# Adjacency layer and sliced attention in one kernel: half-unit tile steps, plain fp32 logits in two banks, and columns held over from row blocks 0 and 2

## The diff under test

- Row blocks 0 and 2 also turn the columns of the next row block (K+1) and hold them in a part of the store that is free then (`kept`); they are contracted after the degrees of K+1. The second reading has 52 units in place of 56.
- The logits of a tile are one fp32 product, in two banks by turns (`bank_c`, `acc[3]`), in place of three fp32r products of a high and a low part; the subtraction that made the low part is gone. The accumulators of the second reading go by three banks.
- The tile steps are listed by half units: TensorE does them after product 4 and after product 8 of a unit, VectorE and GpSimd after each piece.
- A tile is normalised by ScalarE (`Identity` with scale and bias) and no longer by VectorE; a small VectorE operation makes the bias.
- The stores of the slice weights to memory are issued by SyncE, no longer by GpSimd.
- The 17 weight transposes go beside the pieces of row blocks 0 and 1 (before: from row block 2 on) through `bank_d`, with four landing places; the diagonal of every row block is contracted in the next one; the preparation of `x` moves into its own row block; ones are added to a diagonal piece by one operation in place of eight; ScalarE's sums write their unused output to SBUF and no longer to PSUM.

```diff
-HELD = ()
+HELD = (0, 2)
+LEAD = 2
+WEIGHTS = 17
+W_FROM = 9
...
     for K in range(blocks):
-        skip = K + 1 if K in HELD else K
         last = K + 1 if K in HELD else K
-        sums = [("N", h, r, J) for J in range(skip + 1, blocks) for h in range(2) for r in range(2)]
+        sums = [("N", h, r, J) for J in range(last + 1, blocks) for h in range(2) for r in range(2)]
         below = [("C", h, J) for J in range(K) for h in range(2)]
         keep = [("H", h, K + 1) for h in range(2)] if K in HELD else []
-        row, diagonal = [], []
-        for item in sums[:2] + spread(below + keep, sums[2:]) + [("C", h, K) for h in range(2)]:
+        row, diagonal, held = [], [], []
+        for item in sums[:LEAD] + spread(keep + below, sums[LEAD:]) + [("C", h, K) for h in range(2)]:
...
+            order.free(u.buf_before)
+            if J < K:
+                order.waiting.append(u)
+                order.waiting += carried
+                carried = []
+            elif J == K:
+                diagonal.append(u)
+            while len(order.waiting) > 1:
+                order.contract()
         first.append(row)
...
+        order.degrees(K, weights)
+        if held_before:
+            order.waiting += held_before
+            while order.waiting:
+                order.contract()
+        carried = diagonal
+        held_before = held
     for f in range(2, 2 * blocks):
         I, h = block_of(f, blocks), f % 2
         start = I + 2 if I in HELD else I + 1
         for J in range(start, blocks):
-            u = Unit(I, h, J, J == start, J == blocks - 1, (f + 2) % 4)
+            u = Unit(I, h, J, J == start, J == blocks - 1, (f - 2) % 3)
...
-    STEP0 = 3
+    STEP0 = 4
     IN_STEP = TILES - TAIL
-    tile_steps = [[] for _ in range(U2)]
+    tile_steps = [[] for _ in range(2 * U2)]
     for k in range(IN_STEP):
-        tile_steps[STEP0 + k * (U2 - STEP0) // IN_STEP].append(k)
+        tile_steps[2 * STEP0 + k * 2 * (U2 - STEP0) // IN_STEP].append(k)
...
 # TensorE, a tile step
                 q = k - 1
                 if 0 <= q < TILES:
-                    if q >= 1:
-                        wait_step(pe, sm_done, "bias", q - 1)
-                    else:
-                        pe.wait_ge(c_copied, 1 + len(units))
-                    pe.wait_ge(xtl_done, q + 1)
-                    pe.matmul(bank_c[:, :], xnT_hi, W_log_hi[:, :], start=True, stop=False, skip_group_check=True)
-                    pe.matmul(bank_c[:, :], xnT_lo, W_log_hi[:, :], start=False, stop=False, skip_group_check=True)
-                    pe.matmul(bank_c[:, :], xnT_hi, W_log_lo[:, :], start=False, stop=True, skip_group_check=True)\
+                    if q >= 2:
+                        wait_step(pe, sm_done, "bias", q - 2)
+                    elif q == 1:
+
+                        pe.wait_ge(fin_sums, 2)
+                    pe.wait_ge(xtc_done, q + 1)
+                    pe.matmul(bank_l[q % 2][:, :], xnT[:, q % 2, :], W_log[:, :], start=True, stop=True)\
                         .then_inc(lg_done, 1)
...
 # TensorE, the second reading
             for i, (_, u, _) in enumerate(second_plan):
-                while True:
-                    o = next(order)
-                    if u.J == NB - 1 or o.J == o.K:
-                        wait_step(pe, deg_v, "scaled", NB - 1)
-                    contract(o)
-                    if o is u:
+                for _, v, w in order:
+                    matmul(v, w)
+                    if v is u and w == NW // 2 - 1:
+                        for k in tile_steps[2 * i]:
+                            slice_step(k)
+                    if v is u and w == NW - 1:
                         break
                 for f in range(FB):
                     if last_unit[f] + 1 == i:
                         finish(f)
-                for k in tile_steps[i]:
+                for k in tile_steps[2 * i + 1]:
                     slice_step(k)
...
 # ScalarE, a tile step
+            def normalised(q):
+                if q < TILES:
+                    act.wait_ge(shift_done, q // T4 + 1)
+                    if q >= XN:
+                        act.wait_ge(tt_done, q - XN + 1)
+                    act.activation(xn[:, q % XN, :], x1[:, q, :], ACT.Identity, scale=rstd[:, q:q + 1],
+                                   bias=shift[:, q:q + 1]).then_inc(xa_done, 1)
+
             def slice_step(k):
+                normalised(k + 1)
                 if 0 <= k < TILES:
                     act.wait_ge(xt_done, k + 1)
-                    if k >= 1:
-                        act.wait_ge(lg_done, k)
-                    act.activation(xnT_hi, bank_a[:, 0:P], ACT.Copy).then_inc(xtc_done, 1)
+                    if k >= 2:
+                        act.wait_ge(lg_done, k - 1)
+                    act.activation(xnT[:, k % 2, :], xT, ACT.Copy).then_inc(xtc_done, 1)
...
 # VectorE, a tile step
             def slice_logits(k):
-                if 0 <= k < TILES:
-                    dve.wait_ge(xtc_done, k + 1)
-                    dve.tensor_tensor(xnT_lo, bank_a[:, 0:P], xnT_hi, ALU.subtract).then_inc(xtl_done, 1)
...
             def slice_rows(k):
-                q = k + 1
-                if 0 <= q < TILES:
-                    dve.wait_ge(rstd_done, q // T4 + 1)
-                    if q >= XN:
-                        dve.wait_ge(tt_done, q - XN + 1)
-                    src, mean, inv = normed(q)
-                    dve.tensor_scalar(xn[:, q % XN, :], src, mean, inv, ALU.subtract, ALU.mult).then_inc(xa_done, 1)
...
 # GpSimd, a tile step; SyncE stores
                     wait_step(pool, sw_done, "weights", q)
-                    if q < LATE:
-                        pool.dma_start(sw_dram[q * P:(q + 1) * P, :], sw[:, q % 2, :]).then_inc(sw_out[q % 2], 16)
...
+            def store_sw(q):
+                wait_step(sp, sw_done, "weights", q)
+                sp.dma_start(sw_dram[q * P:(q + 1) * P, :], sw[:, q % 2, :]).then_inc(sw_out[q % 2], 16)
```

More of the change, by code:

```diff
@@ L91, in unit, with __init__, matmul, contract @@
     def unit(self, u):
-        pieces = [self.piece("C", u.K, u.h, r, u.J, u) for r in range(2)]
-        u.ready = pieces[-1].n + 1
-        return u, pieces
+        u.pieces = [self.piece("C", u.K, u.h, r, u.J, u) for r in range(2)]
+        u.ready = u.pieces[-1].n + 1
+        return u, u.pieces
+class TensorOrder:
+    def __init__(self):
+        self.items, self.waiting, self.m = [], [], 0
+    def matmul(self, u, w):
+        self.items.append(("matmul", u, w))
+        if w == NW - 1:
+            u.m = self.m
+            self.m += 1
+    def contract(self):
+        u = self.waiting.pop(0)
+        for w in range(NW):
+            self.matmul(u, w)
+    def free(self, u):
+        while u is not None and u.m is None:
+            self.contract()
+    def degrees(self, K, weights):
+        self.items.append(("degrees", K, weights))
 def plan_readings(blocks, ring):
-    first, second, order = [], [], []
+    first, second, order = [], [], TensorOrder()
     buf_user, seq = {}, 0
-    held = {}
+    carried = []
+    held_before = []
+    weights = 0
+    def take(u, buf):
+        u.buf = buf
+        u.buf_before = buf_user.get(buf)
+        buf_user[buf] = u
     for K in range(blocks):
-        skip = K + 1 if K in HELD else K
         last = K + 1 if K in HELD else K
-        sums = [("N", h, r, J) for J in range(skip + 1, blocks) for h in range(2) for r in range(2)]
+        sums = [("N", h, r, J) for J in range(last + 1, blocks) for h in range(2) for r in range(2)]
         below = [("C", h, J) for J in range(K) for h in range(2)]
         keep = [("H", h, K + 1) for h in range(2)] if K in HELD else []
-        row, diagonal = [], []
-        for item in sums[:2] + spread(below + keep, sums[2:]) + [("C", h, K) for h in range(2)]:
+        row, diagonal, held = [], [], []
+        for item in sums[:LEAD] + spread(keep + below, sums[LEAD:]) + [("C", h, K) for h in range(2)]:
+            if K <= 1:
+                while weights < WEIGHTS and W_FROM + 2 * weights < ring.n:
+                    order.items.append(("weight", weights, K - 1))
+                    weights += 1
             if item[0] == "N":
@@ L119, in plan_readings @@
             if kind == "H":
-                u.buf = ("held", h)
-                held.setdefault(K, []).append(u)
+                take(u, ("held", h))
+                held.append(u)
             else:
-                u.buf = ("turned", seq % TURNED)
+                take(u, ("turned", seq % TURNED))
                 seq += 1
-                if J == K:
-                    diagonal.append(u)
-                else:
-                    order.append(u)
-            u.buf_before = buf_user.get(u.buf)
-            buf_user[u.buf] = u
-        first.append(row)
[L132 to L143, removed]
+            order.free(u.buf_before)
+            if J < K:
+                order.waiting.append(u)
+                order.waiting += carried
```

(183 more changed lines are left out.)

241 lines of the change are left out of this document (125 added, 116 removed).

## The computation

```python
x = x + gnn(layernorm(x), adj, W)
x = x + ffn(layernorm(x), ...)

def gnn(x, adj, W):
    A_hat = adj + eye
    d = sum(A_hat, axis=1) ** -0.5
    return relu((d[:, None] * A_hat * d[None, :]) @ (x @ W.T))

def ffn(x):                                   # 8 heads, 64 slices
    xm = x @ W_x.T + b_x
    sw = softmax((xm @ W_slice.T + b_slice) / temp)   # 8192 x 8 x 64
    st = (fx^T sw) / (sum(sw) + 1e-5)
    ot = hydra(st)
    return (sw @ ot) @ out_w.T + out_b
```

## The kernel as it stood

| | before |
|---|---|
| median of 3 runs | 1656.52 us (1653.7 to 1657.01) |
| the profiled execution | 1655.15 us, span 1653.0 us |
| TensorE busy, mean granted clock | 1219.0 us (74%), 0.887 |
| VectorE busy | 1189.4 us (72%) |
| GpSimd busy | 946.2 us (57%) |
| ScalarE busy | 679.2 us (41%) |
| moved by DMA | 438.68 MB, 265 GB/s |
| chain that ended last | PE 38%, DVE 22%, DMA 22%, POOL 10%, issue 5% |

### Profiler output for the unedited kernel

How to read it: one execution, slowest core, us unless ns; L and a number is a source line. 1 busy time by engine, 2 the same in 40 slices (tenths; PEclk the granted TensorE clock), 3 DMA queues, 4 the chain that set the end, 5 groups by cost and what they waited for, 6 DMA issues and landing times.

```text
span 1653.0 us, 13935 instructions
## 1 busy us (share of the span) xinstructions
PE 1219.0 (74%) x3170; PEld 589.4 (36%) x3170; DVE 1189.4 (72%) x1702; ACT 679.2 (41%) x2897; POOL 946.2 (57%) x1266
## 2 busy tenths in 40 slices
PE   1005243477587598598899789898898989896698
PEld 1002021233233243343344344444444444442454
DVE  4566575766867888798699579786868768675644
ACT  2444444544544555455555013433333333335111
POOL 1022312434536465577487558999999899875001
PEclk9998667778799699799899899999999999998589
DMA  8999999999999999999799768887888788794455
GB/s 281 410 313 327 328 316 317 312 300 339 316 293 321 304 294 312 293 290 292 211 292 292 220 196 240 245 248 238 267 251 247 231 250 251 224 265 118 91 134 146
DMA packets 240435, 438.68 MB, mean 265 GB/s; under 512 B 88264, under 2 KB 138568, under 8 KB 240352
## 3 DMA queue, kind: packets, MB, share of 16 engines
q0 software_dynamic: 153472, 288.45, 59.5%
q1 hardware_dynamic: 86880, 149.35, 27.5%
HBM read 415.69 MB, written 20.97 MB: 264 GB/s over the span
## 4 chain that ended last, share of the span: by engine, by line
PE 38%; DVE 22%; DMA 22%; POOL 10%; issue 5%; ACT 2%; SPq 1%; DVEq 0%; ACTq 0%; POOLq 0%
PE acc L608 25%; DMA raw<-in_adj 22%; DVE turned L953 9%; POOL raw L1383 8%; PE acc L808 4%; DVE part_c L973 3%; PE bank_ab L695 3%; DVE part_n L959 2%; DVE raw L969 1%; DVE store L992 1%; ACT bank_ab L831 1%; PE bank_c L688 1%; PE bank_c L690 1%; PE bank_c L689 1%; DVE turned L1157 1%
## 5 line engine op out<-in xcount | busy, mean ns | idle before, releaser
L1383 POOL DMA_DIRECT2D raw<-in_adj x1024 | 726.4, 716 | 506.9 <-DVE part_n L959 232.3
L608 PE MATMUL acc<-turned,store 128*128 128x512 f32 x2048 | 942.4, 618 | 91.0 <-DVE turned L953 79.8
L953 DVE STREAM_TRANSPOSE turned<-raw 128x2048 f32<-128x2048 f32 x256 | 583.9, 2297 | 135.4 <-PE acc L608 128.9
L608 PEld LDWEIGHTS acc<-turned,store 128*128 128x128 f32 x2048 | 405.6, 200 | 605.7 <-issue 522.8
L831 ACT ACTIVATE bank_ab<-raw 128x256 f32<-128x256 f32 x576 | 213.9, 371 | 266.6 <-DMA raw<-in_adj 183.2
L885 ACT ACTIVATE turned<-turned,neg_mx 128x64 f32<-128x64 f32 x512 | 170.6, 336 | 190.0 <-POOL turned L1429 189.6
L973 DVE TENSOR_REDUCE part_c<-raw 128x3 f32<-128x768 f32 x144 | 135.6, 942 | 92.4 <-DMA raw<-in_adj 91.3
L959 DVE TENSOR_REDUCE part_n<-raw 128x1 f32<-128x1024 f32 x112 | 132.2, 1208 | 76.5 <-DMA raw<-in_adj 76.5
L825 ACT ACTIVATE bank_ab<-raw 128x1024 f32<-128x1024 f32 x112 | 114.8, 1025 | 93.0 <-DMA raw<-in_adj 88.5
L638 PE MATMUL bank_d<-mid,row_st 128*128 128x4 f32 x32 | 8.1, 359 | 178.7 <-DVE nat L1023 178.7
L831 ACT ACTIVATION_READ_ACCUMULATOR bank_ab<-raw 128x1 f32 x576 | 107.5, 187 | 0.0
(11 more groups left out here) (220 smaller groups left out, 926.3 us busy)
## 6 DMA issues: line engine op xcount, KB each, us to landing
raw<-in_adj POOLq DMA_DIRECT2D x1024, 256.0 KB, 6.3
raw<-in_adj SPq DMA_DIRECT2D x112, 1024.0 KB, 9.6
raw<-sw_dram SPq DMA_DIRECT2D x64, 256.0 KB, 6.9
sw_dram<-turned POOLq DMA_DIRECT2D x56, 256.0 KB, 4.6
store<-in_x SPq DMA_DIRECT2D x32, 128.0 KB, 5.8
x_in<-in_x SPq DMA_DIRECT2D x16, 256.0 KB, 4.3
out_x<-turned POOLq DMA_DIRECT2D x16, 256.0 KB, 4.4
x_in<-in_L_ffn_hy_in_w SPq DMA_DIRECT2D x9, 256.0 KB, 4.8
```

The costliest lines, as they stand in the source:

```text
L608: ins = pe.matmul(acc[b][:, :], sup[:, u.J * NW + w, :], columns(u)[:, w, :], start=(u.first and w == 0), stop=(u.last and w == NW - 1), s ...
L953: dve.transpose(columns(u)[:, :, p.r * PR:(p.r + 1) * PR].rearrange("p w (u q) -> p u w q", q=Q), raw[:, p.slot, :].rearrange("p (u w q) - ...
L1383: pool.dma_start(raw[Q * a:Q * (a + 1), p.slot, :], src).then_inc(g_in[p.slot], 16)
```

## Timing with the edit

Change in run time: +2.0%.

| | before | after |
|---|---|---|
| median | 1656.76 us (1653.7 to 1657.79, 4 runs) | 1689.62 us (1687.45 to 1691.42, 4 runs) |
| ratio | | 1.0201, 95% interval 1.0183 to 1.0219 |
| profiled span | 1653.0 us | 1689.7 us |
| TensorE busy, clock | 1219.0 us, 0.887 | 1217.3 us, 0.884 |
| VectorE busy | 1189.4 us | 1123.2 us |

The change made the kernel 33 us slower. By the two marks in the last rows of the table, the first reading is 96.6 us longer and the stretch from the last degrees to the last unit is 58.6 us shorter (573.1 to 514.5). What follows, the last tiles and the output, is as before (160.0 and 158.7).

What follows compares the result with a forecast made beforehand. The prediction took DMA queues to bound the first reading and TensorE the second: 1656.5 - 27 (held units) - 27 (logits) + 5 (first reading) = 1607, less a little idle time, 1603 us, range 1576 to 1634.

Steps and rivals of the forecast that it cites:

- what is given back in the first reading: First reading: same bytes, but eight more pieces come turned through GpSimd, four in the first row block; 5 us lost.
- Held columns: Second reading: four of 56 units, 6.87 us of TensorE each, move into the first reading, where there is room; 27 us off.
- the rate of the first row block: First reading's start: queues moved 343 GB/s against 308 on average; falling to average would lose 11 us, 5 counted.
- The logits: Second reading, TensorE: three passes become two of one fp32 product, saving 0.43 us for 64 tiles; another 27 us off.
- 4 us of this idle time: Second reading: a little of the 35 us in which TensorE idled should go too, taking 1607 to 1603 us.
- The strongest way to the other side: Second reading paced by GpSimd, half-unit steps waiting more for ScalarE; no gain, first row block adds 11 us; 1668 us; slower 0.05.
- the sum: Whole kernel: 1656.5 - 27 - 27 + 5 = 1607 us, then 1603 us with a little TensorE idle time gone.

## Review

### Why the prediction was wrong

The prediction was 1603 us, 54 us faster; the kernel took 1689.6 us, 33 us slower than before.

**The cause.** The change rewrote the order in which TensorE contracts the first reading, and that order holds turned buffers too long; these are the three in which VectorE puts transposed columns for TensorE. One unit of each row block from 1 on is left over until after the block's degrees, and the diagonal's two units wait in addition for the first unit of the next row block. So VectorE stops at the row blocks' ends, the five raw slots, in which pieces land, fill, and the DMA queues, which bound this reading, run dry: VectorE's waits for TensorE went from 19.8 to 138.8 us and the first reading grew by 96.6 us. With that order put back alone the kernel took 1598.4 us, 91 us less, and its first reading was 83.5 us shorter. Its two halves, put back alone, gave 1644.3 us (no unit left over) and 1645.5 us (diagonals at once).

The 91 us hold a little more than the change's own part, since the experiment also brought forward the diagonals of row block 6, which were late in the kernel before as well. From the degrees of row block 6 to those of 7 it took 127.2 us there and 121.6 us with the order put back, so an estimate for that part is 6 us. Whether a fourth turned buffer would have hidden the new order was not measured.

**The step that failed** is the one on what is given back in the first reading, where the order cost some 78 to 84 us. The prediction said that this reading has the same bytes and counted 5 us, for eight more pieces turned and loaded through GpSimd. It took the first reading for DMA-bound, which it was (share 0.98 from 100 us to the last degrees), and held that room on TensorE meant that its work could be placed anywhere. But the diff changed when buffers come free, not how much work there is, and the prediction said nothing of that order, though the diff showed it. The trace before had a hint: the longest VectorE wait for TensorE in the first reading, 14.2 us, which ended at 812 us, came after the one row block, 6, whose diagonals were already placed behind the next block's first unit. It lies in the one slice of that reading with a low rate (211 GB/s).

The Trainium skill, Perfetto Trace Analysis, Optimization Strategy, says that the same gap repeating on the engine that should be saturated can mean that there isn't enough room for the next tile. The trace agrees in form, with the GB/s of the DMA engines down to between 151 and 239 once in a row block; but the buffer count was the same before and after, and the runs show that the order of their release made the gap.

**Held columns.** Their gain, four units of 6.87 us off the second reading, was right: with the order put back, the stretch after the last degrees is 27.2 us shorter with them than without. What they cost the first reading was mis-sized: 21.3 us there, not 5. Net they give 6.7 us (1605.0 to 1598.4). The prediction looked for this cost in the rate of the first row block, and little of it is there: the first 100 us moved 348 GB/s with columns held and 356 without. It lies in the order again. The held units are contracted between the degrees and the diagonals, and VectorE's waits for TensorE at these two places, 7.6 and 14.3 us, are 0 and 0.3 us with none held. No run had the diagonals ahead of the held units.

**The logits.** The prediction took another 27 us off TensorE, for one pass of 0.43 us less in each of 64 tiles. That was wrong. It read the mean duration of an fp32r pass, 426 ns, as what it costs TensorE; the recorded passes overlap in the rows below (the profile models a matmul's end), and their starts tell the cost. One tile step of the kernel before (start us, us):

```profile
1227.61 0.27 PE L680 MATMUL bank_ab<-ident,store 128*128 128x128 f32 x1
1227.64 0.48 PE L688 MATMUL bank_c<-W_log_hi,xnT 128*128 128x512 f32 x1
1227.95 0.39 PE L689 MATMUL bank_c<-W_log_hi,xnT 128*128 128x512 f32 x1
1228.18 0.40 PE L690 MATMUL bank_c<-W_log_lo,xnT 128*128 128x512 f32 x1
1228.42 1.02 PE L695 MATMUL bank_ab<-turned,store 128*128 128x512 f32 x2
1229.28 7.03 PE L608 MATMUL acc<-turned,store 128*128 128x512 f32 x16
```

And of the kernel after:

```profile
1189.70 0.27 PE L753 MATMUL bank_ab<-ident,store 128*128 128x128 f32 x1
1189.81 1.02 PE L762 MATMUL acc<-W_log,xnT 128*128 128x512 f32 x2
1190.67 1.02 PE L767 MATMUL bank_ab<-turned,store 128*128 128x512 f32 x2
1191.53 7.03 PE L677 MATMUL acc<-turned,store 128*128 128x512 f32 x16
```

Start to start the fp32r passes take 0.31, 0.23 and 0.24 us, 0.78 together, and the two of an fp32 product 0.86 us together. A whole tile step went from 1.67 us (1229.28 - 1227.61) to 1.83 us (1191.53 - 1189.70): 60 of them cost TensorE 10 us more, not 26 less.

**Waits in the second reading.** From the last degrees to the last unit the kernel still became 58.6 us shorter (573.1 to 514.5), and the held units explain only part of it. TensorE's waits between the last degrees and the last unit, before:

```profile
PE bank_ab L680 <- DVE store L1173: 43.8, 10, 6.5
PE acc L608 <- DVE turned L953: 1.4, 1, 1.4
PE bank_d L671 <- ACT nat L896: 1.3, 1, 1.3
```

And after:

```profile
PE bank_d L744 <- ACT nat L983: 7.2, 1, 7.2
PE acc L677 <- DVE dall L1125: 4.8, 1, 4.8
PE bank_d L744 <- DVE row_st L1217: 0.3, 1, 0.3
```

Before, TensorE waited 43.8 us for VectorE to normalise the next tile. ScalarE does that now, and the tile's transpose waits for nothing. In all, TensorE's idle time there fell by 34 us (46.5 to 12.4). The stretch also took on one unit that was in the first reading before, the one left over at the last degrees (9.2 us). So 27 us for the held units, with 34 us of waits, less 10 us for the logits and 9 us for that unit, make 42 of the 58.6 us; the other 17 us I did not separate (the granted clock rose from 0.95 to 0.99). The prediction counted only 4 us of this idle time. That no single edit was run for it leaves the share of the move to ScalarE, the two banks and the half units open.

**The strongest way to the other side** that was named, GpSimd pacing the second reading at 1668 us, did not occur: TensorE is busy for 421 of 433.5 us there. The sign came out slower, by another path. That the kernel with the order put back takes 1598.4 us, close to 1603, is luck and does not confirm the sum, since the held pieces cost 16 us more and the logits 37 us more than it said, and the waits that went in the second reading, of which it counted 4 us, made up for much of that.

### What to carry to other kernels

Work moved on an engine with much idle time is not free if it holds a buffer that the bounding resource needs: for each reordered piece of work ask which buffer it frees, who waits for that, and how many buffers are left while an engine sits at a barrier, here the degrees. Before a barrier, drain what is ready; after it, do first what frees the buffers that others wait for (both halves were worth about 45 us here). And cost a matmul pass by the distance of its starts, not by its mean duration.

### What the runs showed of the hardware

TensorE's granted clock fell during the idle time at the degrees (0.57 from 453 to 486 us, without a matmul), so that what came next was slow. Two windows of the kernel after, at the end of row block 3, after 33 us without work:

```profile
486.00:496.00 10.00, 9.96 (x23) 5.91 (x24) 5.70 (x7) 3.32 (x13) 6.76 (x10) 0.54 0.93 287
496.00:512.00 16.00, 16.00 (x39) 7.13 (x38) 7.33 (x5) 0.00 (x0) 0.00 (x0) 1.00 0.47 148
```

At 0.54 of the full clock, near the lower level of 1.2 GHz, the left-over unit took 10 us instead of 6.87; then the clock was back at 1.00. The Trainium skill, TensorE: Matmul & The Clock Gate, The HAM clock gate, says that the throttled state is the default and that activity releases it; the trace agrees. So the first unit behind a barrier pays for the idle time before it, here 3 us on the path that frees the buffers.
